# Second product of a routed layer in two parts of the tokens with 64-row tiles; four logits banks and a running sum of marks

## Chip, cores and metric

One core of a Trainium2 chip. The metric is the device time of one launch in microseconds, as the median of several runs.

## Reference, cut to what matters

Images and texts become 2176 tokens (32 x 68) of width 192; one attention layer adds to them. Then a layer with two routings follows, whose matrices are picked by token:

```python
# x: tokens after layernorm
logits_fk = (x @ W_fk + b_fk) @ emb_fk_n.T          # 128 first matrices
logits_rk = (x @ W_rk + b_rk) @ emb_rk_n.T          # 128 second matrices
w_fk, w_rk = top 4 of softmax(logits), others 0, divided by (their sum + 1e-8)
h = einsum('bsnr,bsn->bsr', einsum('bsd,ndr->bsnr', x, f_know), w_fk)    # 192 -> 128
out = einsum('bsnd,bsn->bsd', einsum('bsr,nrd->bsnd', h, r_know), w_rk)  # 128 -> 192
```

The output is the sum of `out` and the tokens before the layernorm. Everything is in float32.

## The kernel before

Engines: PE multiplies and turns (transposes), DVE is the vector engine, ACT the scalar engine, POOL GpSimd, SP issues DMAs. Each engine has its own hand-written order; semaphores join them.

**Attention (0 to 525 us).** A software pipeline over 32 pairs. SP also clears `slots_x` and `slots_g` in DRAM, 28 pieces each. The change touches this stage only in the number of pieces.

**Routing (525 to 620 us).** 17 tiles of 128 tokens, `NT = 17`. Each engine runs `t_step(i)` (L1082 PE, L1356 DVE, L838 ACT, L630 POOL), which works on tiles i to i + 3 at once. For tile i: statistics (DVE L1322, L1328), root (POOL L617 to L621), normalise (ACT L806), turn (PE L1050), copy (ACT L813), query (PE L1058, ACT L819), logits of both routings (PE L1066) into one of two banks, top 8 and their indices (DVE L1337, L1345), marks in place of the four largest logits (DVE L1353), 0/1 marks in bfloat16 (POOL L628), exponentials (ACT L827 of the four, L830 of all 128). `t_position` (PE L1068) finds for each token how many earlier ones chose the same matrix: the last row of the tile before (`last_f` times `place`, and `last_b` times its marks) plus the marks above it in its own tile (`upper_b`). ACT copies that to `place` (L836).

**Slots (620 to 724 us).** From the counts follows how many tiles of 128 rows each matrix gets. 128 main tiles (one per matrix) and 68 spill tiles (for further rows; which matrix is only known at run time, `tile_e`) make 196 tiles, in 49 groups of four. `find_slots(i)` on DVE (L1402) computes for the 8 choices of each token of tile i (four of each routing) the slot; POOL scatters the token rows to `slots_x` by indirect DMA (L644), one DMA for each of the four choices.

**First product (724 to 893 us).** For each group POOL loads 512 rows (L667), PE turns each tile (L1121), DVE copies it to `m_xT` (L1447), PE multiplies with the matrix (L1130), ACT copies the result (L860) and stores it to `slots_h` (L862). SP loads the matrices, and for spill groups reads four numbers of matrices into registers first (L425, L429). PE turns two tiles ahead of the one that it multiplies.

**Gather, sum, scatter (893 to 1068 us).** SP loads all 128 second matrices to `r_all` (L449). For each of 17 tiles POOL gathers four rows per token from `slots_h` (`fetch`, L652), DVE forms the weighted sum (`sum_back`, L1467, L1470), POOL scatters it four times to `slots_g` (`spread_hidden`, L659), two tiles behind the gathers. Four buffers; a gather into a buffer waits for its earlier sum.

**Second product (1068 to 1191 us).** The same code as the first (`multiply_tiles`, `turned_tiles`, `keep_tiles` with `r = 1`), with rows of 128 from `slots_g` and results of 192 to `slots_y`. Main tiles take their matrix from `r_all`, spill tiles (68) from a load of 96 KB each by SP. It begins when all scatters have landed.

**Output (1191 to 1284 us).** POOL gathers from `slots_y` (L652), DVE sums (L1467, L1470) and adds the residual (L1479), SP stores.

## Time and profile before

| | |
|---|---|
| median of 3 runs | 1285.9 us (1281.06 to 1293.51) |
| profiled execution, its own time | 1286.1 us |
| its span, first to last instruction | 1284.4 us |
| mean granted PE clock | 0.718 of full speed |
| busy: PE, DVE, POOL, ACT | 752.9, 752.3, 573.7, 335.5 us |

The span is cut into the stages above. "PE clock" is the granted clock as a share of 2.4 GHz; 0.50 stands for 1.2 GHz throughout. A PE row of the timeline can hold two instructions (x2). An engine's idle time is given with what ended it; on an engine that sets no pace it costs nothing.

### The profile page before, as it was taken

Reading aid. Unit: us, or ns where it says so; the run is one execution under the profiler, and the core shown is the slowest. Engines: PE = TensorE matmul, PEld = TensorE weight load, DVE = VectorE, ACT = ScalarE, POOL = GpSimd, SP = SyncE. Lnnn points to the kernel's source line nnn. Section 1 sums busy time; section 2 is a strip of 40 time slices with the busy share of each in tenths; the row PEclk is TensorE's granted clock in tenths of the full one; section 3 lists DMA queues with packets and bytes.
Section 4 is the critical chain, followed back from the end, with each engine's and each line's share of the span. In section 5 each row is a group of like instructions: output and inputs, shape, how many; then the busy total and the mean of one; then the engine's idle time right before and its main releaser. Section 6 shows DMA issues by size and latency. Waiting matters only on the chain.

```text
span 1284.4 us, 23716 instructions
## 1 busy us (share of the span) xinstructions
PE 752.9 (59%) x5467; PEld 688.3 (54%) x5467; DVE 752.3 (59%) x4632; ACT 335.5 (26%) x1109; POOL 573.7 (45%) x827
## 2 busy tenths in 40 slices
PE   4788988899898998665300389886000006986000
PEld 4788878888898886444200389886000005875000
DVE  1399999999999998233598155443111113543333
ACT  0234334333433333255200033232000003543000
POOL 3244444444444443233277511111777773221676
PEclk9878878787778555566655599899555557989555
DMA  5123222223322220100222499998911115999333
GB/s 184 31 91 125 88 103 84 104 101 125 122 106 84 85 86 8 29 19 10 61 77 78 134 327 334 321 296 289 391 58 51 51 51 196 326 333 304 115 115 102
DMA packets 86159, 179.60 MB, mean 140 GB/s; under 512 B 14480, under 2 KB 48976, under 8 KB 85936
## 3 DMA queue, kind: packets, MB, share of 16 engines
q1 hardware_dynamic: 52848, 91.29, 20.9%
q0 software_dynamic: 19104, 55.21, 13.8%
q10 hardware_dynamic: 14112, 32.12, 6.7%
q14 instruction: 70, 0.57, 0.1%
q8 instruction: 25, 0.41, 0.1%
HBM read 98.18 MB, written 80.38 MB: 139 GB/s over the span
## 4 chain that ended last, share of the span: by engine, by line
DVE 31%; PE 24%; POOL 17%; issue 15%; DMA 9%; SPq 2%; ACT 1%; DVEq 0%; POOLq 0%; ACTq 0%
DVE work L1222 13%; POOL early L652 10%; DVE top L1216 9%; PE bank L1130 9%; POOL slots_g L659 5%; PE bank L1121 4%; DMA early<-slots_g 3%; DVE s_hit L1414 3%; POOL slots_x L644 2%; DMA early<-in_f_know 1%; PE bank L1066 1%; PE bank L892 1%; PE bank L951 1%; PE bank L1058 1%; PE bank L973 1%
## 5 line engine op out<-in xcount | busy, mean ns | idle before, releaser
L1121 PE MATMUL bank<-ident,early 128*96 128x128 f32 (+1 forms) x588 | 136.4, 288 | 315.9 <-DMA early<-slots_g 186.0
L1121 PEld LDWEIGHTS bank<-ident,early 128*96 128x96 f32 (+1 forms) x588 | 84.4, 163 | 325.2 <-issue 300.9
L1447 DVE COPY m_xT<-bank 96x256 f32<-96x256 f32 (+1 forms) x392 | 139.4, 356 | 179.7 <-PE bank L1121 160.9
L860 ACT ACTIVATE m_y<-bank 128x128 f32<-128x128 f32 (+1 forms) x392 | 108.3, 304 | 455.5 <-PE bank L1130 450.5
L1222 DVE MATCH_REPLACE8 work<-top,work 102x68 f32<-102x68 f32 x1024 | 204.7, 212 | 0.0
L1130 PE MATMUL bank<-early,m_xT 96*128 96x128 f32 (+1 forms) x920 | 158.7, 294 | 0.0
L1216 DVE MAX8 top<-work 102x8 f32<-102x68 f32 x1024 | 145.4, 213 | 3.4 <-ACT tru L739 2.1
L1130 PEld LDWEIGHTS bank<-early,m_xT 96*128 96x128 f32 (+1 forms) x920 | 130.0, 200 | 2.4 <-DVE m_xT L1447 0.2
L1467 DVE TENSOR_SCALAR g_sum<-early,weights 128x128 f32<-128x128 f32 (+1 forms) x34 | 13.1, 385 | 198.3 <-DMA early<-slots_h,s_all 141.6
L892 PE MATMUL bank<-xa,early 128*96 128x144 f32 x512 | 104.6, 359 | 17.4 <-DVE early L1240 16.3
L892 PEld LDWEIGHTS bank<-xa,early 128*96 128x96 f32 x512 | 94.7, 208 | 18.9 <-issue 16.2
L973 PE MATMUL bank<-v,pT 68*68 68x17 f32 x768 | 76.6, 251 | 14.5 <-ACT pT L764 14.5
L973 PEld LDWEIGHTS bank<-v,pT 68*68 68x68 f32 x768 | 74.8, 198 | 17.1 <-ACT pT L764 17.1
L592 POOL TENSOR_TENSOR sc<-work,tru 102x544 f32<-102x544 f32 x32 | 42.6, 1333 | 91.4 <-ACT work L777 91.4
L667 POOL DMA_DIRECT2D early<-slots_x x49 | 26.4, 540 | 126.1 <-PE bank L1121 124.4
L652 POOL DMA_INDIRECT early<-slots_y,s_all x68 | 66.4, 976 | 36.3 <-issue 20.4
L652 POOL DMA_INDIRECT early<-slots_h,s_all x68 | 65.0, 956 | 38.7 <-issue 20.1
L644 POOL DMA_INDIRECT slots_x<-xn_all,s_all x68 | 66.5, 977 | 34.4 <-issue 19.2
L1222 DVE MATCH_VALUE_LOAD work<-top,work 102x8 f32 x1024 | 80.4, 78 | 0.0
L659 POOL DMA_INDIRECT slots_g<-g_sum,s_all x68 | 66.5, 978 | 20.7 <-issue 20.1
L540 POOL TENSOR_TENSOR qbd<-qk,head_mask 96x408 f32<-96x408 f32 x64 | 54.3, 868 | 28.5 <-ACT qk L726 28.5
L667 POOL DMA_DIRECT2D early<-slots_g x49 | 26.3, 539 | 82.6 <-PE bank L1121 81.0
(169 smaller groups left out, 1559.1 us busy)
## 6 DMA issues: line engine op xcount, KB each, us to landing
slots_x<-zero SPq DMA_DIRECT2D x28, 672.0 KB, 4.0
early<-slots_x POOLq DMA_DIRECT2D x49, 384.0 KB, 6.7
slots_y<-m_y ACTq DMA_DIRECT2D x49, 384.0 KB, 4.4
slots_g<-zero SPq DMA_DIRECT2D x28, 448.0 KB, 4.8
slots_h<-m_y ACTq DMA_DIRECT2D x49, 256.0 KB, 6.0
early<-slots_g POOLq DMA_DIRECT2D x49, 256.0 KB, 5.1
early<-in_f_know SPq DMA_DIRECT2D x32, 384.0 KB, 6.7
r_all<-in_r_know SPq DMA_DIRECT2D x16, 768.0 KB, 17.1
```

The costliest lines, as they stand in the source:

```text
L540: last = nc.gpsimd.tensor_tensor(qbd[:, g], qk[:, par, g, :].unsqueeze(1).to_broadcast([HALF, HH, S]), head_mask[:].unsqueeze(2).to_broadc ...
L644: nc.gpsimd.indirect_dma_start(slots_x, bass.IndirectOffsetOnAxis(s_all[:, 0, i, k:k + 1], 0), xn_all[:, i, :], None).then_inc(sem[f"sent{ ...
L652: nc.gpsimd.indirect_dma_start(g_in[:, i % DEPTH, k, 0:width], None, src, bass.IndirectOffsetOnAxis(s_all[:, r - 1, i, k:k + 1], 0)).then_ ...
L659: nc.gpsimd.indirect_dma_start(slots_g, bass.IndirectOffsetOnAxis(s_all[:, 1, i, k:k + 1], 0), g_sum[:, i % DEPTH, 0:R], None).then_inc(se ...
L860: nc.scalar.activation(buf[:, d, t, :], bank[2 + t][:, 0:width], ACT.Copy).then_inc(sem[f"m_done{r}"], 1)
L892: nc.tensor.matmul(half, wa[:, 4 * a + c, e * HALF:(e + 1) * HALF], xa[:, :, a:a + 2 * GRID - 1:2, c:c + 2 * GRID - 1:2], start=(a == 0 an ...
L973: last = nc.tensor.matmul(ps_pt[0:S, head * (HD + 1):(head + 1) * (HD + 1)], pT[:, g, h * S:(h + 1) * S], v[:, par, head, :], start=True, ...
L1121: last = nc.tensor.transpose(turn_bank[t][0:rows, c * P:(c + 1) * P], (m_x if r == 0 else m_h)[:, d, t, c:halves * rows:halves], ident[:])
L1130: last = nc.tensor.matmul(bank[2 + t][:, 0:width], m_xT[0:rows, t, c * P:(c + 1) * P], matrix, start=(c == 0), stop=(c == halves - 1))
L1216: last = nc.vector.max(top8[:, c, :], work[:, par, c, :])
L1222: last = nc.vector.match_replace(work[:, par, c, :], top8[:, c, :], work[:, par, c, :], TAKEN)
L1447: nc.vector.tensor_copy(m_xT[0:rows, t, 0:halves * P], turn_bank[t][0:rows, 0:halves * P]).then_inc(sem[f"m_xt{r}"], 1)
```

## The change

**Second product.** The tokens are cut into part 0 (tiles 0 to 6) and part 1 (tiles 7 to 16). Each part has its own slots for the second routing, in tiles of 64 rows: 128 main tiles of 64 and 56 or 80 spill tiles of 64. Two such tiles share a buffer of 128 rows, so there are 23 and 26 groups of 512 rows, 49 as before; 16 groups of each part are main, 7 and 10 are spill. PE turns 128 rows at once, DVE copies them, and PE then multiplies twice, once per half, with two matrices of `r_all`. In main groups each product has 64 columns of stationary data and writes its own 64 partitions. In spill groups both have 128 columns, of which the other half is zero, and add up in the same partitions; PE reads eight numbers of matrices into registers at the start of the group. SP loads no second matrices for spill tiles any more.

**Order.** Part 0's product begins when the scatters of tiles 0 to 6 have landed. ACT issues its row loads (`load_sums`) to a buffer of their own. On DVE the groups' copies stand in one line with the sums of tiles 7 to 16, and in part 1 with the output sums of tiles 0 to 6 (`beside`). The scatters are one tile behind the gathers (before: two). The slots of the second routing are searched tile by tile, right ahead of the tile's first sum (`find_slots(1, i)`). POOL gathers the output rows of part 0 after its last scatter, and those of part 1 after part 1's last store.

**Routing.** Four banks for logits (2, 5, 6, 7) in place of two, so they wait for `t_exped` and `t_marked` four tiles back. PE turns ahead of the logits, and ACT normalises ahead of placing. POOL keeps a running sum of the marks (`t_seen`, bfloat16), which one product with ones (`ones_b`) brings in; `last_f` times `place` is gone, and positions alternate between banks 3 and 4. The exponentials of the four largest are taken once for all tiles after the loop. The tile counts are made for three sets (first routing, second routing part 0, part 1), with 16 counted steps on DVE in place of 10.

The diff, cut to its core:

```diff
+HALVED = P // 2
+PARTS = ((0, 7), (7, NT))
+SPILLS = (SPILL,) + tuple((end - first) * P * K4 // HALVED for first, end in PARTS)
+SPILL_AT = (0, SPILLS[0], SPILLS[0] + SPILLS[1])
+PART_ROWS = ((NE + SPILLS[1]) * HALVED, (NE + SPILLS[2]) * HALVED)
...
+PART_GROUPS = (PART_ROWS[0] // (GROUP * P), PART_ROWS[1] // (GROUP * P))
+PART_MAIN = NE * HALVED // (GROUP * P)
+FIRST_GROUP = (0, PART_GROUPS[0])
...
+            return bank[(2, 5, 6, 7)[i % 4]][:, 0:2 * NE].rearrange("p (r n) -> p r n", r=2)
...
-            for j in range(MAIN, MAIN + DEPTH):
-                load_spill(1, r_know, P, j, j % DEPTH)
...
-            def load_second(j, d):
-                sp.wait_ge(sem["m_mm1"], (j - DEPTH + 1) * GROUP)
-                load_spill(1, r_know, P, j, d)
...
+                if i >= 2:
+                    pool.wait_ge(sem["t_pos"], i - 1)
+                if i >= 1:
+                    pool.wait_ge(sem["t_hot"], i)
+                    if i == PARTS[1][0]:
+
+                        nc.gpsimd.tensor_tensor(seen_before[:], t_seen[:, (i - 1) % 2, 1], t_hot[:, (i - 1) % 3, 1], ALU.add)
+                        nc.gpsimd.memset(t_seen[:, i % 2, 1], 0.0)
+                        nc.gpsimd.tensor_tensor(t_seen[:, i % 2, 0], t_seen[:, (i - 1) % 2, 0], t_hot[:, (i - 1) % 3, 0], ALU.add).then_inc(sem["t_seen"], 1)
+                    else:
+                        nc.gpsimd.tensor_tensor(t_seen[:, i % 2], t_seen[:, (i - 1) % 2], t_hot[:, (i - 1) % 3], ALU.add).then_inc(sem["t_seen"], 1)
                 pool.wait_ge(sem["t_marked"], i + 1)
-                if i >= 3:
-                    pool.wait_ge(sem["t_pos"], i - 1)
                 nc.gpsimd.tensor_scalar(t_hot[:, i % 3], t_e[:, i % 2], MARK / 2, None, ALU.is_ge).then_inc(sem["t_hot"], 1)
...
-                if i >= DEPTH - 2:
-                    spread_hidden(i - DEPTH + 2)
-            for i in range(NT - DEPTH + 2, NT):
-                spread_hidden(i)
-            for d in range(DEPTH):
-                pool.wait_ge(sem[f"spread{d}"], 16 * K4 * in_turn(d))
-            load_all_rows(1)
-
-            for d in range(DEPTH):
-                pool.wait_ge(sem[f"m_out{d}"], 2 * 16 * in_turn(d, GROUPS))
-            for i in range(NT):
-                fetch(2, i, slots_y, D)
+                if i >= 1:
+                    spread_sums(i - 1)
+            spread_sums(NT - 1)
+
+            for g, (first, end) in enumerate(PARTS):
+                for d in range(DEPTH):
+                    pool.wait_ge(sem[f"m_out{d}"], 16 * (in_turn(d, GROUPS) + in_turn(d, FIRST_GROUP[g] + PART_GROUPS[g])))
+                for i in range(first, end):
+                    fetch(2, i, slots_y[part_of(i)], D)
...
-                    nc.scalar.activation(e_all[:, i, r, :], t_top[:, i % 2, r, 0:K4], ACT.Exp, bias=t_nm[:, i % 2, r:r + 1],
-                                         accum_out=e_sum[:, i, r:r + 1])
-                for r in range(2):
-                    last = nc.scalar.activation(t_junk[:, i % 2, r, :], logits_of(i)[:, r, :], ACT.Exp, bias=t_nm[:, i % 2, r:r + 1],
+                    last = nc.scalar.activation(t_junk[:, i % 2, r, :], logits_of(i)[:, r, :], ACT.Exp, bias=t_nm[:, i, r:r + 1],
...
             def t_step(i):
                 if 0 <= i + 2 < NT:
                     t_turned(i + 2)
+                if i + 3 < NT:
+                    t_norm(i + 3)
                 if i >= 0:
                     t_placed(i)
                 if 0 <= i + 2 < NT:
                     t_query(i + 2)
-                if i + 3 < NT:
-                    t_norm(i + 3)
                 if i >= 0:
                     t_exped(i)
...
+            def load_sums(g, j):
+                d = j % DEPTH
+                if j >= DEPTH:
+                    act.wait_ge(sem["m_turn1"], (j - DEPTH + 1) * GROUP)
+                act.dma_start(m_h[:, d], slots_g[g][(j - FIRST_GROUP[g]) * GROUP * P:(j - FIRST_GROUP[g] + 1) * GROUP * P, :].rearrange("(p t) d -> p t d", p=P)).then_inc(sem[f"h_in{d}"], 16)
...
+            for g, (first, end) in enumerate(PARTS):
+                act.wait_ge(sem["summed1"], end)
+                for d in range(DEPTH):
+                    act.wait_ge(sem[f"spread{d}"], 16 * K4 * in_turn(d, end))
+                stop = FIRST_GROUP[g] + PART_GROUPS[g]
+                for j in range(FIRST_GROUP[g], FIRST_GROUP[g] + DEPTH):
+                    load_sums(g, j)
+                for j in range(FIRST_GROUP[g], stop):
+                    keep_second(g, j)
+                    if j + DEPTH < stop:
+                        load_sums(g, j + DEPTH)
...
                 pe.wait_ge(sem["t_qd"], i + 1)
-                if i >= 2:
-                    pe.wait_ge(sem["t_exped"], i - 1)
-                    pe.wait_ge(sem["t_marked"], i - 1)
+                if i >= 4:
+                    pe.wait_ge(sem["t_exped"], i - 3)
+                    pe.wait_ge(sem["t_marked"], i - 3)
                 nc.tensor.matmul(logits_of(i).rearrange("p r n -> p (r n)"), t_q[:], emb_t[:], start=True, stop=True).then_inc(sem["t_logit"], 1)
 
             def t_position(i):
 
+                at = bank[3 + i % 2][:, 0:2 * NE]
                 if i < NT:
                     pe.wait_ge(sem["t_hot"], i + 1)
+                if i >= 2:
+                    pe.wait_ge(sem["t_placed"], i - 1)
+                if i == NT:
+                    nc.tensor.matmul(bank[3 + NT % 2][:, 2 * NE:3 * NE], ones_b[:], seen_before[:], start=True, stop=True)
                 if i >= 1:
-                    pe.wait_ge(sem["t_placed"], i)
-                    nc.tensor.matmul(bank[3][:, 0:2 * NE], last_f[:], place[:, i - 1].rearrange("p r n -> p (r n)"), start=True, stop=False)
-                    last = nc.tensor.matmul(bank[3][:, 0:2 * NE], last_b[:], t_hot[:, (i - 1) % 3].rearrange("p r n -> p (r n)"),
-                                            start=False, stop=(i == NT))
+                    pe.wait_ge(sem["t_seen"], i)
+                    last = nc.tensor.matmul(at, ones_b[:], t_seen[:, i % 2].rearrange("p r n -> p (r n)"), start=True, stop=(i == NT))
                 if i < NT:
-                    last = nc.tensor.matmul(bank[3][:, 0:2 * NE], upper_b[:], t_hot[:, i % 3].rearrange("p r n -> p (r n)"),
-                                            start=(i == 0), stop=True)
+                    last = nc.tensor.matmul(at, upper_b[:], t_hot[:, i % 3].rearrange("p r n -> p (r n)"), start=(i == 0), stop=True)
                 last.then_inc(sem["t_pos"], 1)
...
+            def turn_second(j, t):
+                d = j % DEPTH
+                if t == 0:
+                    pe.wait_ge(sem[f"h_in{d}"], 16 * (j // DEPTH + 1))
+                if j >= 1:
+                    pe.wait_ge(sem["m_xt1"], (j - 1) * GROUP + t + 1)
+                nc.tensor.transpose(turn_bank[t][:, 0:P], m_h[:, d, t, :], ident[:]).then_inc(sem["m_turn1"], 1)
+            def multiply_second(j, t, matrices, spill):
+                pe.wait_ge(sem["m_xt1"], j * GROUP + t + 1)
+                if j >= 1:
+                    pe.wait_ge(sem["m_done1"], (j - 1) * GROUP + t + 1)
+                for h, matrix in enumerate(matrices):
+                    if spill:
+                        last = nc.tensor.matmul(bank[2 + t][:, 0:D], m_xT[:, t, h * P:(h + 1) * P], matrix, start=(h == 0), stop=(h == 1))
+                    else:
+                        last = nc.tensor.matmul(bank[2 + t][h * HALVED:(h + 1) * HALVED, 0:D], m_halves[:, t, h, :], matrix, start=True, stop=True)
+                last.then_inc(sem["m_mm1"], 1)
+            def second_product(g, j, matrices, spill):
+                stop = FIRST_GROUP[g] + PART_GROUPS[g]
+                for t in range(0, GROUP, AHEAD):
+                    for ahead in range(t + AHEAD, t + 2 * AHEAD):
+                        if ahead < GROUP:
+                            turn_second(j, ahead)
+                        elif j + 1 < stop:
+                            turn_second(j + 1, ahead - GROUP)
+                    for now in range(t, t + AHEAD):
+                        multiply_second(j, now, matrices[2 * now:2 * now + 2], spill)
+            pe.wait_ge(sem["r_in"], 16 * (NE // R_CHUNK))
+            for g in range(2):
                 for t in range(AHEAD):
+                    turn_second(FIRST_GROUP[g], t)
+                for jj in range(PART_GROUPS[g]):
+                    if jj < PART_MAIN:
+                        matrices = [r_all[:, jj * 2 * GROUP + e, :] for e in range(2 * GROUP)]
+                    else:
+                        at = SPILL_AT[1 + g] + (jj - PART_MAIN) * 2 * GROUP
+                        numbers = nc.values_load_multi_w_load_instructions(
+                            tile_e[0:1, at:at + 2 * GROUP], engines=[mybir.EngineType.PE], min_val=0, max_val=NE - 1,
+                            skip_runtime_bounds_check_because="tile_e is a count of matrices, cut off at NE - 1")[1]
+                        matrices = [r_all[:, bass.ds(e, 1), :].squeeze(1) for e in numbers]
+                    second_product(g, FIRST_GROUP[g] + jj, matrices, jj >= PART_MAIN)
...
+            dve.wait_ge(sem["m_mm0"], GROUPS * GROUP)
+            nc.vector.memset(m_xT[:], 0.0).then_inc(sem["halves_cleared"], 1)
+            dve.wait_ge(sem["halves_cleared"], 1)
+            def turned_second(j):
+                for t in range(GROUP):
+                    dve.wait_ge(sem["m_turn1"], j * GROUP + t + 1)
+                    if j >= 1:
+                        dve.wait_ge(sem["m_mm1"], (j - 1) * GROUP + t + 1)
+                    nc.vector.tensor_copy(m_halves[:, t], turn_bank[t][:, 0:P].rearrange("p (h s) -> p h s", h=2)).then_inc(sem["m_xt1"], 1)
...
-            turned_tiles(0, HALF, 2)
-            for i in range(NT):
+            def first_sums(i):
+                find_slots(1, i)
                 sum_back(1, i, R)
-            turned_tiles(1, P, 1)
-            for i in range(NT):
+            def beside(g, tiles, step):
+                done = 0
+                for n in range(PART_GROUPS[g]):
+                    turned_second(FIRST_GROUP[g] + n)
+                    while done < len(tiles) and (done + 1) * PART_GROUPS[g] <= (n + 1) * len(tiles):
+                        step(tiles[done])
+                        done += 1
+                assert done == len(tiles)
+            def output(i):
                 sum_back(2, i, D)
+            for i in range(*PARTS[0]):
+                first_sums(i)
+            beside(0, range(*PARTS[1]), first_sums)
+            beside(1, range(*PARTS[0]), output)
+            for i in range(*PARTS[1]):
+                output(i)
```

Rows of the order of instructions. PE in the routing loop, before (`bank5` holds logits, `bank3` positions, `bank1` queries; the name in brackets is a semaphore waited for):

```order
L1066 MATMUL bank5<-emb_t,t_q 128x256 [waits t_marked,t_exped,t_qd]
L1050 MATMUL bank0<-ident,xn_all 96x128 [waits t_xt,t_norm]
L1050 MATMUL bank0<-ident,xn_all 96x128
L1074 MATMUL bank3<-place,last_f 128x256 [waits t_placed,t_hot]
L1075 MATMUL bank3<-t_hot,last_b 128x256
L1078 MATMUL bank3<-t_hot,upper_b 128x256
L1058 MATMUL bank1<-t_xT,w_rt 128x128 [waits t_qd,t_xt]
```

PE in the routing loop, now:

```order
L1078 MATMUL bank0<-ident,xn_all 96x128 [waits t_xt,t_norm]
L1078 MATMUL bank0<-ident,xn_all 96x128
L1094 MATMUL bank2<-emb_t,t_q 128x256 [waits t_marked,t_exped,t_qd]
L1107 MATMUL bank4<-t_seen,ones_b 128x256 [waits t_seen,t_placed,t_hot]
L1109 MATMUL bank4<-t_hot,upper_b 128x256
L1086 MATMUL bank1<-t_xT,w_rt 128x128 [waits t_qd,t_xt]
```

The turn moved ahead of the logits, and one product of the positions is gone.

PE in a main group of the second product, before (`bank7`, `bank0` hold turned rows, `bank3`, `bank4` results):

```order
L1121 MATMUL bank7<-ident,early 128x128 [waits m_xt1]
L1130 MATMUL bank3<-r_all_49,m_xT 128x192 [waits m_done1,m_xt1]
L1121 MATMUL bank0<-ident,early 128x128 [waits m_xt1,m_in3]
L1130 MATMUL bank4<-r_all_49,m_xT 128x192 [waits m_done1,m_xt1]
L1121 MATMUL bank1<-ident,early 128x128 [waits m_xt1]
```

PE in the same place now:

```order
L1181 MATMUL bank6<-ident,m_h 128x128 [waits m_xt1]
L1181 MATMUL bank7<-ident,m_h 128x128 [waits m_xt1]
L1192 MATMUL bank2<-r_all_49,m_xT 64x192 [waits m_done1,m_xt1]
L1192 MATMUL bank2<-r_all_49,m_xT 64x192
L1192 MATMUL bank3<-r_all_49,m_xT 64x192 [waits m_done1,m_xt1]
L1192 MATMUL bank3<-r_all_49,m_xT 64x192
```

Turns come in pairs, and each tile has two products.

DVE beside part 0's product now, from the last copy of a group to the sum of tile 7 (before, these copies began after the last sum, and the search lay ahead of the first product):

```order
L1533 COPY m_xT<-bank7 128x2x64 [waits m_mm1,m_turn1]
L1475 SCALAR_TENSOR_TENSOR s_over<-place,base 128x128
L1477 TENSOR_TENSOR s_at<-s_over,place 128x128 [waits slot_steps1]
L1480 SCALAR_TENSOR_TENSOR s_hit,s_f<-iota_e,idf,s_at 128x128 [waits slot_steps1]
L1480 SCALAR_TENSOR_TENSOR s_hit,s_f<-iota_e,idf,s_at 128x128 x3
L1484 SCALAR_TENSOR_TENSOR s_i<-idf,s_f 128x4 [waits slot_steps1]
L1487 TENSOR_SCALAR s_i<-s_i 128x4 [waits slot_steps1]
L1488 TENSOR_SCALAR s_i<-s_i 128x4
L1489 TENSOR_SCALAR s_i<-s_i 128x4
L1491 ISA s_i<-s_i 128x8 [waits slot_steps1]
L1493 ISA s_all<-s_i 128x8 [waits slot_steps1]
L1550 TENSOR_SCALAR g_sum<-early,weights 128x128 [waits spread3,got3,slots_known1]
```

Search and sum of a tile now stand between two groups' copies on DVE.

## Rows read from the trace of the kernel before

**Rows 1.** Busy time by stage: us, busy of each engine (count), PE clock, DMA share, GB/s
```profile
525.00:620.00 95.00, 55.77 (x196) 40.36 (x197) 34.57 (x228) 44.61 (x186) 31.17 (x67) 0.61 0.07 19
...
724.00:893.00 169.00, 143.61 (x1176) 138.92 (x1176) 82.35 (x196) 53.53 (x196) 26.40 (x49) 0.94 0.95 300
893.00:1068.00 175.00, 0.00 (x0) 0.00 (x0) 23.42 (x68) 0.00 (x0) 131.52 (x136) 0.50 0.36 128
1068.00:1191.00 123.00, 98.16 (x588) 86.89 (x588) 57.01 (x196) 54.80 (x196) 26.35 (x49) 0.92 0.90 305
1191.00:1284.40 93.40, 0.00 (x0) 0.00 (x0) 35.05 (x85) 0.00 (x0) 66.35 (x68) 0.51 0.37 105
```
**Rows 2.** Costliest groups, POOL's indirect DMAs
```profile
L652 POOL DMA_INDIRECT early<-slots_h,s_all x68 | 65.0, 956 | 38.7 <-issue 20.1
...
L659 POOL DMA_INDIRECT slots_g<-g_sum,s_all x68 | 66.5, 978 | 20.7 <-issue 20.1
```
**Rows 3.** Timeline, the first gathers of the two last gather stages
```profile
894.08 1.02 POOL L652 DMA_INDIRECT early<-slots_h,s_all  x1 [18.27 <-DMA slots_h<-m_y]
...
1191.55 1.00 POOL L652 DMA_INDIRECT early<-slots_y,s_all  x1 [15.90 <-DMA slots_y<-m_y]
```
**Rows 4.** Timeline of one routing step: start us, us, engine, line
```profile
575.08 0.67 PE L1066 MATMUL bank<-emb_t,t_q 128*128 128x256 f32 x2 [2.19 <-issue]
...
577.39 0.27 POOL L621 TENSOR_SCALAR t_mv<-t_mv 128x1 f32<-128x1 f32 x1
...
578.43 0.54 ACT L806 ACTIVATE xn_all<-t_h,t_mv 128x192 f32<-128x192 f32 x1
...
580.02 0.19 ACT L830 ACTIVATION_READ_ACCUMULATOR t_junk<-bank,t_nm 128x1 f32 x1
...
580.32 1.19 PE L1066 MATMUL bank<-emb_t,t_q 128*128 128x256 f32 x2 [2.19 <-issue]
```
**Rows 5.** Source view of the logits' line: ns min/median/max, first and last start
```profile
L1066 PE MATMUL bank<-emb_t,t_q x34: 379/634/795, 532.5 to 619.3; 128*128 128x256 f32 x34
```
**Rows 6.** Groups by form, POOL in the routing stage
```profile
L628 POOL TENSOR_SCALAR t_hot<-t_e 128x256 bf16<-128x256 f32 x16 | 13.8, 864 | 5.8 <-DVE t_e L1353 4.6
```
**Rows 7.** DMA issues: KB each, median us to landing
```profile
early<-slots_g POOLq DMA_DIRECT2D x49, 256.0 KB, 5.1
...
slots_g<-g_sum,s_all POOLq DMA_INDIRECT x68, 2.3
```
**Rows 8.** The chain of waits, hits of two slot searches: start us, us
```profile
632.33 2.28 DVE s_hit L1414 x16
636.38 2.31 DVE s_hit L1414 x16
```
**Rows 9.** Groups by form, DVE's sums, gathers of width 192 and 128
```profile
L1470 DVE SCALAR_TENSOR_TENSOR g_sum<-early,weights,g_sum 128x192 f32<-128x192 f32 x51 | 21.4, 419 | 1.8
L1470 DVE SCALAR_TENSOR_TENSOR g_sum<-early,weights,g_sum 128x128 f32<-128x128 f32 x51 | 18.0, 352 | 1.8
```
**Rows 10.** Timeline of the second product, turns and a product
```profile
1074.76 0.42 PE L1121 MATMUL bank<-ident,early 128*128 128x128 f32 x1
...
1075.62 0.42 PE L1121 MATMUL bank<-ident,early 128*128 128x128 f32 x1
...
1078.76 0.27 PE L1121 MATMUL bank<-ident,early 128*128 128x128 f32 x1
...
1078.87 0.49 PE L1130 MATMUL bank<-r_all,m_xT 128*128 128x192 f32 x2
...
1079.20 0.27 PE L1121 MATMUL bank<-ident,early 128*128 128x128 f32 x1
```
**Rows 11.** Timeline of the second product, PE after a rest
```profile
1165.68 0.33 PE L1121 MATMUL bank<-ident,early 128*128 128x128 f32 x1 [2.61 <-DMA early<-in_r_know]
...
1169.64 0.32 PE L1121 MATMUL bank<-ident,early 128*128 128x128 f32 x1
```
**Rows 12.** Source view of SP's register loads: ns min/median/max
```profile
L425 SPq TENSOR_LOAD <-tile_e x34: 295/305/1231, 822.0 to 1179.8; - x34
```

367 lines of the change are left out of this document (185 added, 182 removed).

## The prediction

> **What bounds the kernel now.** I read the table by stages first, then the first and last rows of each stage, then the rows of the engine that paces it, and the order of the instructions last. The profiled execution has a span of 1284.4 us and took 1286.1; the runs have a median of 1285.9, so a sum made against the profile needs no shift.
>
> The table [rows 1] shows that the stages change hands. In 525 to 620 (routing) no engine is full: PE 56 of 95 us, ACT 45, DVE 35, POOL 31. That is a ring of waits. In 893 to 1068 (gather rows of the first product, sum, scatter the sums) POOL issues 136 indirect DMAs and PE does nothing. In 1068 to 1191 (second product) PE is busy 98 of 123 us at a mean clock of 0.92 while DMA is at 0.90 and 305 GB/s: transfers pace it. In the last 93 us POOL issues 68 gathers and PE rests again. An indirect DMA is 0.96 to 0.98 us [rows 2] and 0.30 us pass before the next, so a tile's four take 5.1 us; 136 take 174 us, from 894.1 [rows 3] to 1068, and 68 take 87 us from 1191.55 [rows 3]. So from 893 on POOL's queue and the transfers of the product take turns, and the change lets them overlap.
>
> **Routing.** One step: logits start at 575.08, DVE takes peaks and then the statistics of a later tile, POOL takes the root and ends at 577.66, 2.58 us after the logits, ACT normalises at 578.43 to 578.97, four exponentials with their read-outs follow to 580.22, and the next logits start at 580.32 [rows 4], because they wait for `t_exped` two tiles back. The first and last logits are 532.5 and 619.3 [rows 5]: 86.8 over 16 steps, 5.4 us each. With four banks that wait is gone; PE turns before the logits, and ACT normalises before placing. What is late next is another ring: logits to end of POOL's root 2.58 us, 0.1 to ACT, normalise 0.54, place about 0.38, query 0.37, 0.1 to PE: 4.1 us, and 0.5 more where PE is at its low clock. I take 4.3. The running sum gives POOL one more operation a step; the nearest row is the mark itself, 0.86 us [rows 6], and with two of them and the root of about a microsecond POOL's step is under 3. The product with `last_f` goes from PE. So 16 x (5.4 - 4.3) = 18 us off. Bounds: 6 us if the new sum got into the ring whole (0.7 a step), 24 us at 3.9 a step. The count of tiles has six more short DVE operations (about 1 us), and the first slots come about 1 us earlier, since half the search moved away; these cancel. After that POOL's 68 scatters pace, as before.
>
> **Gather, sum and scatter, with part 0 beside them: +30 us.** POOL now goes 8 batches of gathers and 7 of scatters before part 0 is complete: 15 x 5.1 = 76 us. Landing 2.3, issue on ACT 0.4 and the load's 5.1 [rows 7] make it 84 us after the start. From here DVE has 23 groups and 10 tiles in one line, 2.3 groups a tile, and POOL waits in its own queue for `summed1` of the tile before: everything behind that scatter waits with it.
> - A DVE tile costs the slot search plus the sum. Two searches at once now take 636.38 - 632.33 = 4.05 us, of which eight hits are 2.28 [rows 8]; with half of the hits and narrower operands about 2.9. The sum is four operations of about 0.35, with small gaps 1.5 [rows 9]. Together 4.4 us.
> - A group on PE: at the high clock (2.4 GHz) a tile comes every 1079.20 - 1078.76 = 0.44 us, at the low one (1.2 GHz) every 0.86 (1074.76 to 1075.62) [rows 10]. It is one instruction of 128 columns and two of 192, so the product is three quarters: 0.33 or 0.65. Now each tile has the turn and two products: 0.77 us, a group 3.06; at the low clock 1.5 and 6.0. The bound from below is that the second product costs nothing (1.74 a group), from above that it costs a whole tile again (3.5 a group, 22 us more over 49 groups).
> - While DVE works on its tile, PE still has two tiles of products queued, 1.3 us, and then rests some 3 us. So a tile's period is 2.3 x 3.06 + 4.4 - 1.3 = 10.1 us at the high clock, level with POOL's 10.2. But a rest has a price. After one of 2.6 us at 1165.68 the turns become long again, 0.42 us, and the first shorter one is at 1169.64 [rows 10, 11]. Some 3.5 us at half speed lose 1.75 us of each period: 11.9. I take 11.5.
> - The stage: 84 + 10 x 11.5 + last scatter 5.1 = 204, against 174 now: 30 us more. About half is the late start (tile 7's sum stands behind three groups that begin only then), half the period.
>
> The turns use the whole array and the main products half of its columns each, four switches a main group. No row here has such a switch. Its price lies between nothing and what a turn takes, a quarter of 0.44, 0.11 us: at most 0.44 a group, 14 us over the 32 main groups. I take nothing, as the nearest rows, turn after product, show no gap [rows 10]. TensorEngine Tiling (Array Packing), Key Properties, in the Trainium skill says that changing the tiling mode drains the engine; by that rule the sum would lie towards 1258, and no run shown here can tell.
>
> **Second part: -18 us.** 26 groups x 3.06 = 80. Ten of them begin with a register load by PE itself: on SP it takes 0.30 us, at most 1.23 [rows 12], so 4 us, up to 12. Seven output tiles stand in DVE's line, five operations of up to 0.42 [rows 9], with gaps 2.3 us each, of which PE's queue hides 1.3: with some waiting 8. Both ends (scatter landing, load, last copy, store landing) 13. That is 105 against 1191.55 - 1068 = 123. The DMA floor is lower: 256 KB in [rows 7] and half as much again out are 640 KB a group, 2.15 us at 305 GB/s [rows 1], 56 us for 26 groups, and the 68 loads of matrices from SP are gone. DVE's copies, 0.3 us each, stay behind PE. What was hidden behind transfers before, PE's own pace, is the limit now.
>
> **Last gathers: -36 us.** Seven tiles are fetched beside part 1; ten remain, 28 indirect DMAs fewer at 1.28 us [rows 2]. The tail behind the last one stays.
>
> Sum: -18 + 30 - 18 - 36 = -42, so 1286 - 42 = 1244 us. The work that hides these transfers is the matmul line itself; if it is cut short nothing comes back, since POOL's and DVE's lines then set the pace.
>
> **Rivals.**
> 1. The two half-column products run beside each other. They write different partitions of one bank and use different columns. For it: nothing in their waits separates them. Against it: no row shows two matmuls at once, and the spilled groups use all columns. A main group would cost 1.74 at the high clock, and transfers 2.15. Part 0's main groups then keep up with POOL (2.3 x 1.74 + 3.1 = 7.1 against 10.2), the stage ends some 16 us late instead of 30, and part 1 is 16 x 2.15 + 10 x 3.06 + 25 = 90: -18 + 16 - 33 - 36 = -71, or 1215 us. TensorEngine Tiling (Array Packing), Key Properties, in the Trainium skill says that tiles of the array work in parallel; by that rule this rival would be the likely one. The rows show each product as two instructions, one behind the other, also where the next is ready [rows 10]; so I hold it below the forecast.
> 2. Slower: PE stays at its low clock through both parts. The place is PE's rest of about 3 us in each period while DVE searches slots. In the first product, with hardly a rest, the clock was 0.94; in routing, with a gap in each step, 0.61 [rows 1]. If the group costs g, the two stages and the gathers change by 10 x (2.3g + 3.1) + 89 - 174 + 26g + 25 - 123 - 36, which with routing's -18 is 49g - 206. It turns slower at g = 4.2, that is with 39% of the group's work done at the low clock; in full it is 49 x 6.0 - 206 = +88, 1374 us. At g = 4.4, the mean if PE is at the low clock just under half the time, 1296 us.
> 3. The change does in the product what it says and the routing ring does not shorten, because POOL's root, with its extra sum, paces it as before. Only 6 us come from there: 1256 us. Against it: POOL is busy 31 of 95 us there [rows 1].
>
> **How the numbers follow.** Forecast as worked out 0.52, rival 1 0.25, rival 2 0.10, rival 3 0.13. The forecast's own bounds: the period between 10.2 and 13 us (-13, +15), register loads up to +8, routing -6 or +12. The likeliest case alone is 1222 to 1275. With rival 1 below and the mild form of rival 2 above I give 1210 to 1286. A change of 1% is about what a measurement of this kernel tells from none. Faster by over 1% is nearly all of the forecast, and rivals 1 and 3: 0.85; within 1% 0.06, the upper ends of the forecast and the mildest of rival 2; slower 0.09.
>
> **What would show it.** Right: logits 4.1 to 4.6 us apart; POOL's scatter of tile 7 waiting some 20 us for its sum, later ones 1 to 2 us each; the stage from the first gather to the last scatter about 204 us; the time from last scatter to the first gather of tile 7 about 105 us; ten tiles of gathers at 5.1 us at the end; PE busy in nearly all of part 1. Wrong: a second product of the same tile starting before the first ended (rival 1); turns of 0.42 us throughout the groups (rival 2); logits still over 5 us apart (rival 3); indirect DMAs clearly longer than 0.98 us beside DVE's copies; or main groups dearer than spilled ones, which would be the cost of the switch.

## The result, and the profile after

The changed kernel takes 1201.85 us (median of 10 runs, 1198.19 to 1206.13) against 1285.09 for the kernel before in the same runs: a ratio of 0.9348, 95% interval 0.9316 to 0.9379. I forecast 1244 us and gave 1210 to 1286; the time lies below that range. Rival 1 said 1215. The profiled execution has a span of 1201.2 us.

First the change by stage. The stages are cut at the first gather, at POOL's first DMA behind the last scatter, and at the first gather that needs the second product's last results.

| | forecast | before | after | change |
|---|---|---|---|---|
| span's start to the first gather | -18 | 894.1 [rows 3] | 873.0 | -21 |
| from there to POOL's first DMA behind the last scatter | +30 | 174.2 | 188.0 | +14 |
| second part, to the gathers that wait for it | -18 | 123.3 | 82.3 | -41 |
| from there to the end of the span | -36 | 92.9 | 57.9 | -35 |

The kernel before has this row at the second cut; the changed one goes on with the gather at 1060.99, shown further down:
```profile
1068.30 2.21 POOL L667 DMA_DIRECT2D early<-slots_g  x4 [1.56 <-DMA slots_g<-g_sum,s_all]
```
The sum is -83, as the two spans say. Two of my four terms hold within 3 us. The two with the second product in them were too dear by 16 and 23 us.

The busy time by stage of the changed kernel, to be read against [rows 1] (stretch; us; busy us of PE, PE's weight loads, DVE, ACT and POOL with counts; PE clock, DMA share, GB/s):
```profile
525.00:601.00 76.00, 50.43 (x165) 33.58 (x165) 34.29 (x226) 33.17 (x126) 40.92 (x84) 0.50 0.08 23
...
873.00:1061.00 188.00, 76.65 (x460) 52.51 (x460) 83.63 (x416) 29.14 (x92) 132.19 (x137) 0.67 0.55 190
...
1061.00:1143.00 82.00, 71.41 (x520) 53.27 (x520) 37.41 (x139) 31.65 (x104) 26.55 (x28) 0.94 0.77 260
```
PE now has 77 us of work where it had none, and POOL's busy time there is unchanged (131.5 before, 132.2 now). The second part has PE busy 71 of 82 us.

**Routing.** Its rows in the timeline, against [rows 4], and the logits' own line, against [rows 5]:
```profile
575.26 1.22 PE L1094 MATMUL bank<-emb_t,t_q 128*128 128x256 f32 x2
...
578.11 0.27 POOL L621 TENSOR_SCALAR t_mv<-t_mv 128x1 f32<-128x1 f32 x1
578.34 0.67 POOL L635 TENSOR_TENSOR t_seen<-t_seen,t_hot 128x256 bf16<-128x256 bf16 x1
578.48 0.55 ACT L811 ACTIVATE xn_all<-t_h,t_mv 128x192 f32<-128x192 f32 x1 [2.31 <-POOL t_mv L621]
578.93 0.36 ACT L838 ACTIVATE place<-bank 128x256 f32<-128x256 f32 x1
...
579.08 0.66 PE L1078 MATMUL bank<-ident,xn_all 128*96 128x128 f32 x2 [1.32 <-ACT xn_all L811]
...
579.19 0.35 ACT L824 ACTIVATE t_q<-bank,rt_b 128x128 f32<-128x128 f32 x1
...
579.60 0.80 PE L1094 MATMUL bank<-emb_t,t_q 128*128 128x256 f32 x1
```
```profile
L1094 PE MATMUL bank<-emb_t,t_q x34: 631/634/796, 532.1 to 600.5; 128*128 128x256 f32 x34
```
These logits are 4.34 us apart (575.26 to 579.60); over the 16 steps the mean is 4.28 (532.1 to 600.5), against 5.43 before. Root, normalise, place, query and logits follow one another as forecast; the turn of the next tile, which waits for the normalising (579.08), also stands ahead of the logits. And the running sum (0.67 us) stands behind the root, outside the ring.

**The product.** A main group and a spilled one, in part 1 (start, us):
```profile
1071.50 0.44 PE L1181 MATMUL bank<-ident,m_h 128*128 128x128 f32 x2
1071.87 0.87 PE L1192 MATMUL bank<-r_all,m_xT 128*64 128x192 f32 x8
1072.67 0.44 PE L1181 MATMUL bank<-ident,m_h 128*128 128x128 f32 x2
...
1110.89 0.38 PE L1181 MATMUL bank<-ident,m_h 128*128 128x128 f32 x2
1111.11 1.47 PE L1190 MATMUL bank<-r_all,m_xT 128*128 x8
1112.41 0.38 PE L1181 MATMUL bank<-ident,m_h 128*128 128x128 f32 x2
```
Two turns and the products of two tiles repeat every 1.17 us in a main group and every 1.52 in a spilled one. So a main group is 2.34 us and a spilled one 3.04. My 3.06 is right for the spilled form only. The profile shows each product as two instructions, so the x8 of a row are the four products of two tiles. Cut off at 1072.0 and 1072.1 (main), and at 1111.2 and 1111.3 (spilled), the same rows show how many instructions had begun by then:
```profile
1071.87 0.38 PE L1192 MATMUL bank<-r_all,m_xT 128*64 128x192 f32 x2
...
1071.87 0.55 PE L1192 MATMUL bank<-r_all,m_xT 128*64 128x192 f32 x4
...
1111.11 0.33 PE L1190 MATMUL bank<-r_all,m_xT 128*128 x1
...
1111.11 0.49 PE L1190 MATMUL bank<-r_all,m_xT 128*128 x2
```
The modelled end moves by 0.16 to 0.17 us a row in both, but half-column instructions come two to a step. That was the sign that I had named for rival 1.

**POOL beside part 0.** PE's first turn, the wait that follows it, and the change to the results' gathers:
```profile
955.23 1.09 PE L1181 MATMUL bank<-ident,m_h 128*128 128x128 f32 x4 [87.71 <-DMA m_h<-slots_g]
```
```profile
967.66 0.99 POOL L671 DMA_INDIRECT slots_g<-g_sum,s_all  x1 [11.73 <-issue]
...
988.08 0.99 POOL L671 DMA_INDIRECT slots_g<-g_sum,s_all  x1 [0.30 <-issue]
...
998.34 0.99 POOL L671 DMA_INDIRECT slots_g<-g_sum,s_all  x1 [0.31 <-issue]
...
1060.99 0.98 POOL L664 DMA_INDIRECT early<-slots_y,s_all  x1 [0.30 <-issue]
...
1143.32 0.94 POOL L664 DMA_INDIRECT early<-slots_y,s_all  x1 [39.37 <-DMA slots_y<-m_y]
```
PE starts 82.3 us after the first gather (forecast 84). POOL waits 11.7 us for tile 7's sum where I said some 20. From there the scatters of one tile and the next are 10.2 to 10.4 us apart with 0.30 between instructions, as they were before the product began: its line is full, and the groups fit beside it.

### The profile page after: what moved, and what is told of

Same layout as the page of the kernel before. It is cut to its first block, busy times and chain, and to the rows that moved or that the text cites. A ratio compares the mean times of both kernels' runs of the same rounds, so it can differ in the third digit from the quotient of the medians.

```text
span 1201.2 us, 23743 instructions
## 1 busy us (share of the span) xinstructions
PE 788.4 (66%) x5829; PEld 692.6 (58%) x5829; DVE 760.8 (63%) x4775; ACT 329.3 (27%) x1042; POOL 556.6 (46%) x795
## 3 DMA queue, kind: packets, MB, share of 16 engines
q0 software_dynamic: 15184, 42.36, 11.2%
q10 hardware_dynamic: 21168, 44.97, 10.7%
## 4 chain that ended last, share of the span: by engine, by line
DVE 30%; PE 28%; POOL 17%; issue 14%; DMA 7%; ACT 2%; SPq 1%; DVEq 1%; POOLq 0%; ACTq 0%
DVE work L1284 13%; DVE top L1278 9%; POOL early L664 6%; PE bank L1158 6%; POOL slots_x L656 5%; POOL slots_g L671 4%; PE bank L1150 3%; PE bank L1190 3%; PE bank L1192 2%; PE bank L1181 2%; PE bank L920 2%; DMA early<-in_f_know 2%; PE bank L979 1%; PE bank L1094 1%; PE bank L1001 1%
## 5 line engine op out<-in xcount | busy, mean ns | idle before, releaser
L1516 DVE COPY m_xT<-bank 96x256 f32<-96x256 f32 x196 | 82.3, 420 | 121.5 <-PE bank L1150 119.1
L1150 PE MATMUL bank<-ident,early 128*96 128x128 f32 x392 | 78.2, 282 | 114.5 <-DMA early<-slots_x 95.4
L1150 PEld LDWEIGHTS bank<-ident,early 128*96 128x96 f32 x392 | 55.0, 170 | 119.0 <-issue 113.0
L1158 PE MATMUL bank<-early,m_xT 96*128 96x128 f32 x784 | 122.1, 279 | 0.0
L890 ACT ACTIVATE m_y<-bank 128x192 f32<-128x192 f32 x196 | 60.8, 331 | 211.5 <-PE bank L1192 164.7
L920 PE MATMUL bank<-xa,early 128*96 128x144 f32 x512 | 104.3, 358 | 17.4 <-DVE early L1302 16.3
L1181 PE MATMUL bank<-ident,m_h 128*128 128x128 f32 x196 | 46.0, 323 | 101.1 <-DMA m_h<-slots_g 100.5
L861 ACT ACTIVATE m_y<-bank 128x128 f32<-128x128 f32 x196 | 53.5, 277 | 207.8 <-PE bank L1158 204.9
L1533 DVE COPY m_xT<-bank 128x128 f32<-128x128 f32 x196 | 46.7, 286 | 96.6 <-PE bank L1181 96.6
L1158 PEld LDWEIGHTS bank<-early,m_xT 96*128 96x128 f32 x784 | 104.9, 195 | 0.2 <-DVE m_xT L1516 0.2
L920 PEld LDWEIGHTS bank<-xa,early 128*96 128x96 f32 x512 | 94.2, 207 | 18.8 <-issue 16.3
L664 POOL DMA_INDIRECT early<-slots_y,s_all x68 | 65.0, 957 | 68.0 <-DMA slots_y<-m_y 39.4
L1181 PEld LDWEIGHTS bank<-ident,m_h 128*128 128x128 f32 x196 | 24.6, 156 | 124.3 <-issue 105.1
L1001 PEld LDWEIGHTS bank<-v,pT 68*68 68x68 f32 x768 | 71.1, 189 | 19.0 <-ACT pT L769 19.0
```

Of the source, the lines that this page charges most:

```text
L664: nc.gpsimd.indirect_dma_start(g_in[:, i % DEPTH, k, 0:width], None, src, bass.IndirectOffsetOnAxis(s_all[:, r - 1, i, k:k + 1], 0)).then_ ...
L890: nc.scalar.activation(m_y[:, d, t, :], bank[2 + t][:, 0:D], ACT.Copy).then_inc(sem["m_done1"], 1)
L920: nc.tensor.matmul(half, wa[:, 4 * a + c, e * HALF:(e + 1) * HALF], xa[:, :, a:a + 2 * GRID - 1:2, c:c + 2 * GRID - 1:2], start=(a == 0 an ...
L1001: last = nc.tensor.matmul(ps_pt[0:S, head * (HD + 1):(head + 1) * (HD + 1)], pT[:, g, h * S:(h + 1) * S], v[:, par, head, :], start=True, ...
L1150: last = nc.tensor.transpose(turn_bank[t][0:HALF, c * P:(c + 1) * P], m_x[:, d, t, c:D:2], ident[:])
L1158: last = nc.tensor.matmul(bank[2 + t][:, 0:R], m_xT[0:HALF, t, c * P:(c + 1) * P], m_w[0:HALF, d, t, c * R:(c + 1) * R], start=(c == 0), s ...
```

## The experiments

Theory A is rival 1 with a price: the two half-column products of a tile run beside each other in the array, and each change between full and half columns costs something. Theory B is its rival: the products run one behind the other, and only their weight loads are shorter. Each batch had its own runs of the kernel before (medians 1287.7 to 1290.7), so I compare ratios; 0.001 is 1.3 us. The changed kernel's is 0.9348.

**All columns for all groups.**
```
-                    second_product(g, FIRST_GROUP[g] + jj, matrices, jj >= PART_MAIN)
+                    second_product(g, FIRST_GROUP[g] + jj, matrices, True)
```


> The main groups take the spilled groups' form: 128 columns padded with zeros, two products added up in one bank region. Theory A (in the changed kernel the two 64-column products of a tile run beside each other in the array, less a price for the switch between full and half columns): two tiles go from 1.17 us to the spilled groups' 1.52, a group from 2.34 to 3.04, so 16 groups give +11 us in part 1 and 0 to +11 in part 0, which stands beside the indirect DMAs: 1213 us (1211 to 1224). Theory B (only the shorter weight loads of 64 columns make the main groups cheap, the products themselves run one behind the other) expects the same here; this run gives the size. If the main groups are cheaper for a third reason (matrices known at build time, no register loads): no change, 1202.

Measured 1212.8 us, 0.9403 (0.9353 to 0.9453). The two-tile period is 1.52 us, in main groups too; part 1, from the first gather of part 0's results to the first one that needs part 1's, takes 90.0 us for 82.3. That is +7.7 where the products alone give +11. The first gather to the last scatter is 189.8 us for 186.8. This run says more than I asked of it: every group costs what my forecast had taken, and the kernel still takes 1213 us and not 1244. Two steps of PE beside the gathers, and the clock in them:
```profile
986.75 1.57 PE L1190 MATMUL bank<-r_all,m_xT 128*128 128x192 f32 x8 [1.83 <-DVE m_xT L1533]
...
994.89 1.57 PE L1190 MATMUL bank<-r_all,m_xT 128*128 128x192 f32 x8 [1.78 <-DVE m_xT L1533]
```
```profile
978.58:1015.00 36.42, 28.77 (x182) 27.43 (x183) 23.70 (x119) 11.44 (x36) 27.39 (x28) 1.00 0.70 215
```
Between the two rows lie two groups, 6.08 us, and one tile on DVE, which costs PE the other 2.06 us. I come back to this below.

**Same instructions, same columns.**
```
-   ... matmul(bank[2 + t][h * HALVED:(h + 1) * HALVED, 0:D], m_halves[:, t, h, :], ...
+   ... matmul(bank[2 + t][0:HALVED, h * D:(h + 1) * D], m_halves[:, t, h, :], ...
```


> Both 64-column products of a main tile write the same 64 rows of the bank, in two ranges of its columns, so they need the same half of the array; instructions, sizes and weight loads are those of the changed kernel, and the second half of each tile's rows does not reach the output. Theory A: eight instructions 0.16 us apart are 1.30 us, with turns 0.22 and a switch 0.15 two tiles take 1.67, a group 3.34; part 1 +16 us, part 0 0 to +10: 1218 us (1215 to 1230), above the run with full columns. Theory B: weight loads are as short as before, so nothing changes: 1202 us (1199 to 1205).

Measured 1223.5 us, 0.9484 (0.9421 to 0.9548). Main groups in part 1 of this kernel:
```profile
1087.21 0.44 PE L1181 MATMUL bank<-ident,m_h 128*128 128x128 f32 x2
1087.58 1.51 PE L1192 MATMUL bank<-r_all,m_xT 128*64 128x192 f32 x8
1089.03 0.44 PE L1181 MATMUL bank<-ident,m_h 128*128 128x128 f32 x2
```
Nothing but the place of the result differs, and the eight instructions take 1.45 us from their start to the next turn instead of 0.80. The period is 1.82, even longer than with full columns. Part 1 is 98.6 us, +16.3. Theory A said +16, from a period of 1.67; the period is longer than that, and waits of the changed kernel, counted further down, took up most of the rest. Theory B falls: it had no change.

The rows give the price of a switch too. From turn to product it is 0.37 us in main groups and 0.22 in spilled ones, so 0.15 on the way to half columns. Eight instructions in 1.30 us are 0.163 each in a spilled pair; four such steps are 0.65 in a main one, and 0.80 pass before the next turn: 0.15 on the way back. 0.22 + 0.65 + 2 x 0.15 = 1.17, the period. The run with both products in the same half has the same two differences, 0.37 for 0.22 and 1.45 for 1.30. A main group has four switches, 0.6 us; my bound of 0.44 was too low. TensorEngine Tiling (Array Packing), Key Properties, in the Trainium skill has both halves: tiles of the array work in parallel, and changing the mode drains the engine. This trace agrees with both, at 0.15 us a change.

**Half the switches.** PE turns the next group's four tiles, then takes four products.
```
-                for t in range(0, GROUP, AHEAD):
-                    for ahead in range(t + AHEAD, t + 2 * AHEAD):
+                for t in range(0, GROUP, GROUP):
+                    for ahead in range(t + GROUP, t + 2 * GROUP):
...
-                    for now in range(t, t + AHEAD):
+                    for now in range(t, t + GROUP):
...
-                for t in range(AHEAD):
+                for t in range(GROUP):
                     turn_second(FIRST_GROUP[g], t)
```


> PE turns the four tiles of the next group in a row and then takes the four tiles' products, in place of two and two, so a main group has two switches between full and half columns and not four. If a switch costs 0.12 to 0.15 us: main group 2.34 to 2.05 to 2.1, 16 groups of part 1 give -4 us, part 0 is paced by POOL: 1198 us (1196 to 1200). If switches cost nothing: 1202. If the copies on DVE come too late for this order (turns then wait for copies that wait for products): 1203 to 1208.

Measured 1210.9 us, 0.9388 (0.9335 to 0.9441): not faster, and by the ratios 5 us slower, with intervals that overlap. In the traces part 1 is 86.9 us for 82.3.
```profile
1086.01 0.65 PE L1181 MATMUL bank<-ident,m_h 128*128 128x128 f32 x4 [0.50 <-DMA m_h<-slots_g]
1086.60 1.52 PE L1192 MATMUL bank<-r_all,m_xT 128*64 128x192 f32 x16
1089.15 0.66 PE L1181 MATMUL bank<-ident,m_h 128*128 128x128 f32 x4 [1.03 <-DMA m_h<-slots_g]
```
The work is shorter, 1089.15 - 1.03 - 1086.01 = 2.11 us for 2.34, but the rows are now wanted half a group sooner and come late. My third case blamed DVE's copies; this run shows the row loads.

**Earlier loads, and both.** ACT issues a load ahead of a group's copies:
```
+                    if j + DEPTH < stop:
+                        load_sums(g, j + DEPTH)
                     keep_second(g, j)
-                    if j + DEPTH < stop:
-                        load_sums(g, j + DEPTH)
```


> ACT issues the load of the rows four groups on ahead of a group's copies and not behind them; two and two turns as in the changed kernel. The waits of PE for rows inside part 1 (about 2 us beside the one at its start) go: 1200 us (1198 to 1202). If the load is late for its bandwidth, not for its issue, nothing changes.

> Four turns, then four products, as in e10, with the loads issued earlier as in e11. In e10 a main group without waits was turns 0.59 and products 1.44, 2.03 us for 2.34, but rows came 0.5 to 1.2 us late in most groups. If only the issue was late: main groups 2.05, 1197 us (1195 to 1201). If the transfers themselves are the limit at this pace (rows in and results out share the DMA engines with the gathers): the waits stay, 1205 us or more.

Alone: 1202.7 us, 0.9309 (0.9286 to 0.9332). Two waits of PE for rows inside the main groups (0.49 us at 1091.57 and 1.01 at 1094.98 in the changed kernel) are gone and part 1 is 80.5 us; by the medians nothing changes, by the ratios it gains 5 us, and the intervals touch, so the size stays open. With four turns: 1207.4 us, 0.9347 (0.9321 to 0.9373), no gain over the changed kernel. Neither of my cases: the waits for rows went, and then DVE's copies do hold this order up (part 1 is 82.4 us, against 80.5 with two and two). Turns of a main and of a spilled group:
```profile
1085.02 0.86 PE L1181 MATMUL bank<-ident,m_h 128*128 128x128 f32 x4
...
1087.26 0.86 PE L1181 MATMUL bank<-ident,m_h 128*128 128x128 f32 x4
...
1115.99 0.94 PE L1181 MATMUL bank<-ident,m_h 128*128 128x128 f32 x4
...
1119.50 0.95 PE L1181 MATMUL bank<-ident,m_h 128*128 128x128 f32 x4
```
Main groups are 2.24 us apart (2.80 where DVE has an output tile) and spilled ones 3.51, 0.47 more than with two and two. In this order the fourth turn needs a copy that itself needs the last product before these turns. Ten spilled groups give back 4.7 us, more than 16 main groups gain (1.6).

**Tiles ahead of groups.** In part 0, DVE takes a tile's search and sum before the copies of a group (part 1 unchanged).
```
                 for n in range(PART_GROUPS[g]):
+                    while g == 0 and done < len(tiles) and done * PART_GROUPS[g] <= n * len(tiles):
+                        step(tiles[done])
+                        done += 1
                     turned_second(FIRST_GROUP[g] + n)
```


> DVE takes each tile's search and sum ahead of the groups' copies in part 0 and not behind them. My forecast put the late start to tile 7's sum standing behind groups whose rows come late: then POOL's wait of 11.7 us at the scatter of tile 7 falls to 2 us or less, all else keeps its pace of 10.2 us a tile: 1192 us (1190 to 1195). Rival: part 0's products are the longer line from there on, and end as late as before or later because tiles now stand ahead of them: 1200 to 1206.

Measured 1195.3 us, 0.9258 (0.9205 to 0.9311), 12 us below the changed kernel by the ratios and 7 by the medians; in the traces it is 12 from the first gather to the end of the span. POOL's wait at tile 7 is gone (1.8 us are left at the next), the first gather to the last scatter is 176.0 us for 186.8. Part 0's results then come 4.3 us late for POOL, so both of my cases hold in part.

**No overlap.** Part 0's product starts behind all scatters.
```
-                act.wait_ge(sem["summed1"], end)
+                act.wait_ge(sem["summed1"], NT)
```
(and the same for the landed scatters; on DVE all sums come before part 0's copies)

> Part 0's product starts only when all sums have been scattered; nothing else changes, and its 23 groups then stand alone between the last scatter and the gathers of its results. The gather stage loses POOL's wait of 11.7 us at tile 7 (187 to 175), then 16 groups at 2.34, 7 at 3.04 and ends of 13 make 72 us that nothing covers: 1202 - 12 + 72 = 1262 us (1255 to 1270). Rival: indirect DMAs and product disturb each other when they run together (they share the DMA engines), so apart each is faster: below 1250.

Measured 1258.5 us, 0.9756 (0.9702 to 0.9811). First gather to last scatter 174.7 us, then 71.1 until the results' first gather. Its row for that stretch:
```profile
1051.00:1122.00 71.00, 61.72 (x460) 44.25 (x460) 22.46 (x92) 27.63 (x92) 1.03 (x2) 0.91 0.66 220
```
The overlap is worth 71 less the 12 us wait that it brings, and part 1 is 4.9 us longer with it (82.3 for 77.5): 54, where the medians say 57 and the ratios 52. And 186.8 in the changed kernel is these 174.7, the wait of 11.7 and 0.4: the product beside them does not slow the indirect DMAs. The rival falls.

**Two banks for logits again.**
```
-            return bank[(2, 5, 6, 7)[i % 4]] ...
+            return bank[(2, 5)[i % 2]] ...
...
-                if i >= 4:
-                    pe.wait_ge(sem["t_exped"], i - 3)
+                if i >= 2:
+                    pe.wait_ge(sem["t_exped"], i - 1)
```


> The changed kernel with the logits in two banks again, so the logits of a tile wait for the exponentials and marks two tiles back; everything else of the change stays. If the waits for the bank were what held routing at 5.4 us a step, the two exponentials left behind the query (about 0.4 us each) come back into the ring: step 4.34 to 5.1, 16 steps are +12 us: 1214 us (1209 to 1217). Rival: the shorter step came from the new order on ACT and PE or from the exponentials taken out; then no change, 1202.

Measured 1215.9 us, 0.9427 (0.9364 to 0.9491); logits at 572.07 and
```profile
576.81 0.21 ACT L832 ACTIVATION_READ_ACCUMULATOR t_junk<-bank,t_nm 128x1 f32 x1
...
577.13 0.76 PE L1094 MATMUL bank<-emb_t,t_q 128*128 128x256 f32 x1 [0.61 <-issue]
```
A step is 5.06 us, and the logits start right behind the last read-out, as in [rows 4]. Over the loop the logits take 79.1 us (537.6 to 616.7), against 68.4 in the changed kernel and 86.8 before. So the banks carry 10.7 of the 18.4 us, with the rest of the change in place. How the other 7.7 divide between the exponentials of the four largest, the sum of marks and the orders was not told apart.

**The old order of a routing step.** ACT normalises behind place and query, PE turns behind the logits (the two moves of the change taken back together).

> The changed kernel with the old order of a routing step: ACT normalises behind place and query, PE turns behind the logits; four banks stay. My forecast read the ring as root, normalise, place, query, logits on ACT; with the normalising taken behind the query the ring could even be shorter, but the next turn comes later. I expect little: step 4.3 to 4.6, 1204 us (1200 to 1209). Rival: the order is what bought the step, 5 us or more again, 1214.

Measured 1197.4 us, 0.9291 (0.9236 to 0.9346): 7 us below the changed kernel by the ratios and 4 by the medians, with intervals that overlap. The loop settles it: first to last logits are 61.4 us (537.4 to 598.8) for 68.4. One step:
```profile
567.66 0.54 ACT L811 ACTIVATE xn_all<-t_h,t_mv 128x192 f32<-128x192 f32 x1
567.82 1.22 PE L1094 MATMUL bank<-emb_t,t_q 128*128 128x256 f32 x2 [0.46 <-ACT t_q L824]
...
568.83 0.63 PE L1078 MATMUL bank<-ident,xn_all 128*96 128x128 f32 x2
...
569.50 0.38 ACT L818 ACTIVATE t_xT<-bank 96x256 f32<-96x256 f32 x1 [0.61 <-PE bank L1078]
...
569.94 1.22 PE L1086 MATMUL bank<-t_xT,w_rt 96*128 96x128 f32 x4
...
571.19 0.37 ACT L824 ACTIVATE t_q<-bank,rt_b 128x128 f32<-128x128 f32 x1 [0.88 <-PE bank L1086]
571.46 0.54 ACT L811 ACTIVATE xn_all<-t_h,t_mv 128x192 f32<-128x192 f32 x1
571.61 0.80 PE L1094 MATMUL bank<-emb_t,t_q 128*128 128x256 f32 x1 [0.46 <-ACT t_q L824]
```
3.79 us here for 4.34, on average 3.84 for 4.28. With the old order the root and the normalising leave the ring: the turn takes rows that were ready at 568.20 (567.66 + 0.54), and logits, turn, copy, product and query alone go round. In the changed kernel the turn ahead of the logits waits for the normalising, and so for the root. So this part of the change costs 0.44 us a step on average, 7.0 us in all. Which of the two moves it is was not told apart.

**Nine and eight tiles.**
```
-PARTS = ((0, 7), (7, NT))
+PARTS = ((0, 9), (9, NT))
```


> Nine tiles in part 0 and eight in part 1, in place of seven and ten. POOL's line is full from the first gather on except for one wait, so part 0's product (25 groups, about 65 us of PE at the high clock, and 8 tiles of DVE work beside it) should still end with the last scatter. Then part 1 has two spilled groups fewer (2 x 3.04 = 6 us) and two tiles of gathers fewer stand behind it (10 us): 1186 us (1183 to 1191). Rival: part 0 starts 20 us later and ends by as much too late: 1196 to 1206.

Measured 1210.7 us, 0.9374 (0.9315 to 0.9433). The end came as forecast (part 1 76.0 us, last gathers 39.4 for 49.4), but first gather to last scatter took 205.8 for 186.8. My 1186 was wrong; the rival had the mechanism, and its range of 1196 to 1206 was too low as well. Two scatters beside part 0:
```profile
1021.97 0.99 POOL L671 DMA_INDIRECT slots_g<-g_sum,s_all  x1 [2.63 <-DVE g_sum L1553]
...
1033.07 0.99 POOL L671 DMA_INDIRECT slots_g<-g_sum,s_all  x1 [1.21 <-DVE g_sum L1553]
```
A tile every 11.1 to 13.9 us with a wait for its sum. 25 groups beside 8 tiles are 3.1 a tile. The three groups between these two scatters are 7.0 us, so a tile on DVE costs PE 4.1 here, more than the 2.1 with all columns: PE rests 2.5 us and not 1.8, and behind some of these rests it runs at its low clock. The line of groups and tiles, not POOL's, is the longer one here. With 2.3 groups a tile, 2.3 x 2.34 + 4.1 = 9.5, it was just the shorter.

**The versions that follow from this.** Nine and eight tiles, tiles ahead of groups in part 0, and the searches of the second routing all done beside the first nine sums, where DVE has time (cut to its core):
```
             def first_sums(i):
-                find_slots(1, i)
                 sum_back(1, i, R)
+                if i < PARTS[0][1]:
+                    for late in range(NT * (i + 1) // (PARTS[0][1] + 1), NT * (i + 2) // (PARTS[0][1] + 1)):
+                        find_slots(1, late)
```


> Nine and eight tiles, sums ahead of the groups in part 0, and all slot searches of the second routing done beside the first nine tiles. In the run with nine and eight alone POOL waited 14.5 us at the start of part 0 and 1 to 3 us at each scatter behind it, 31 us in all, since DVE's line (3.1 groups at 2.4 us and a tile of 4.2) was longer than POOL's 10.2. With 2.0 a tile on DVE the line is 9.4, so POOL's full line of 174 us is back: 1211 - 30 = 1181 us (1176 to 1187). If the groups themselves are later than that (PE's clock low beside sparse work): 1190 to 1200.

> The run before with the old order in routing (e6: step 3.8 us, -8 us there) and the earlier loads of rows: 1181 - 7 - 2 = 1172 us (1167 to 1180).

The first took 1178.0 us, 0.9133 (0.9103 to 0.9163), with 174.9 us from first gather to last scatter. The second, with the old routing order and the earlier loads, took 1170.5 us, 0.9084 (0.9049 to 0.9120). It beats both kernels, the changed one by 34 us by the ratios. The first of the two also settles how the indirect DMAs fare beside the product: from 988 to 1049 the DMA share is 0.80 with the product and it is 0.33 over the whole stage in the run with no overlap; the stage takes 174.9 and 174.7 us. In it POOL waits for part 0 only between these two:
```profile
1042.85 0.95 POOL L671 DMA_INDIRECT slots_g<-g_sum,s_all  x1 [0.30 <-issue]
1049.43 0.97 POOL L664 DMA_INDIRECT early<-slots_y,s_all  x1 [5.62 <-DMA slots_y<-m_y]
```

## Why the prediction missed

The sum was 42 us too dear. Two steps failed, both in what the second product costs PE, and the run with all columns tells them apart: there every group has my price, 3.04 us for 3.06, and the kernel takes 1213 us. So the larger part of the miss, about 31 us, is not the price of a group.

**First step: what a pause costs PE.** The prediction has "So a tile's period is 2.3 x 3.06 + 4.4 - 1.3 = 10.1 us", and with 1.75 us for a slow clock behind each rest it took 11.5; for part 1 it has "so 4 us, up to 12" for the register loads and "with some waiting 8" for the output tiles. With groups at that very price, a tile on DVE costs PE 2.1 us where the sum has 4.4 - 1.3 + 1.75 = 4.85. DVE's tile is as long as I said (4.15 us, from 990.40 to 994.55), but PE's queue hides half of it, and the granted clock stays at 1.00 in the rows shown above. In the changed kernel, with its shorter main groups, PE rests 2.5 us and the slow clock follows some of the rests, so the term for it was not wrong in kind; POOL's line covered it. The line of groups and tiles is 2.3 x 3.04 + 2.1 = 9.1 us a tile, POOL's 10.2 sets the pace, and the stage is 13 of my 16 us shorter (191 for 204). Part 1 of that run has no wait of PE for rows, for DVE or for a register load from 1082.68 to its end: 90.0 us for my 105. The loads, which are long,
```profile
L1215 PEldq TENSOR_LOAD <-tile_e x17: 590/1296/1889, 1018.4 to 1135.0; - x17
```
and the output tiles are 12 of these 15 us. The two ends are the rest, and that is two errors against each other: they take 8 us and not 13, but PE's first steps run at its low clock (0.52 granted from 1064.9 to 1071.5 in the changed kernel), 3 us that the sum had at nothing.

**Second step: the price of a main group.** "Now each tile has the turn and two products: 0.77 us, a group 3.06" holds for spilled groups (3.04) and not for main ones (2.34), whose half-column products run beside each other. It was in the text as rival 1, with a chance of 0.25. I held it low because [rows 10] show each product as two instructions one behind the other; but those all need the same columns, so they could not speak on it. Its worth is the difference between the two runs, 3 us beside the gathers and 7.7 in part 1 by the traces, 7 us in all by the ratios. In part 1 16 main groups at 0.70 less are 11.2; the changed kernel loses 3.9 of them again to waits that the longer groups hide: 1.6 for rows, 0.65 ahead of the first spilled group (a row load or the first register load, not told apart), and four of 0.4 for copies behind output tiles. The time of rival 1, 1215 us, is no sign for it: a kernel without its mechanism takes 1213. Its sign is in the rows and in the run with the same columns. Rival 1 gave 90 us for part 1, where 82.3 were measured, since it kept the loads and the output tiles.

Term by term:

- **Second part, -18 forecast, -41 measured.** 15 us by the first step, 8 by the second.
- **Beside the gathers, +30 forecast, +14 measured.** 13 us by the first step, 3 by the second. The start (84 us, 82.3 measured) was right. The wait at tile 7 is 11.7 us for 20, and 14.9 with all columns; its mechanism is shown by the run with tiles ahead of groups.
- **Routing, -18 forecast, -20 measured** (first scatter of slots 616.7 for 636.4). A step is 4.28 us on average where I took 4.3, with the ring that I named. That the two moved steps lengthen this ring I did not see: I read them as part of the gain.
- **Last gathers, -36 forecast, -35 measured.** As worked out: 28 gathers fewer.
- **The switch.** Taken at 0, bounded at 0.44 us a group; by the rows 0.6. It is the difference between 1.74, rival 1's group, and 2.34.
- **Rival 2** is there in small. After a rest of 4.24 us the eight instructions of two tiles take 1.55 us and not 0.87:
```profile
1013.71 1.55 PE L1192 MATMUL bank<-r_all,m_xT 128*64 128x192 f32 x8 [4.24 <-DVE m_xT L1533]
```
  But the mean clock from 955 to 1061 is 0.81, and POOL's full line covers the rest. **Rival 3** falls with the step of 4.28 us.
- **The range.** The bounds that I gave for the likeliest case add up to 1225 and 1279, not to 1222 and 1275; it changes nothing here.

## What to carry to other kernels

When a product is cut into halves that use different columns or rows of PE's array, price it both ways, one behind the other and beside each other, and count the changes of mode as a term of their own; rows of full-size products say nothing on it. A pause of another engine is not lost in full to the one that waits: ask how much work it still has queued, and do not add a term for each pause. Here such terms were the larger error. Run the kernel once with the price that the forecast took: it tells a wrong price from a wrong sum. Where two engines' lines run beside each other, write down both periods: here a part's split, the order of sums and copies, and one search moved early decided which line was the longer. The order of sums and copies was worth 12 us by itself, and the three together 28 by the ratios; the split alone gained nothing. Where an order is changed along with a wait, follow the ring once more for the order alone: the wait was the gain here, and the order took some of it back.

## What the runs showed of the hardware that I had not expected

- Of two fp32 products of 64 columns into different halves of a bank's partitions, one instruction each begins in a step of 0.163 us; with both in the same half, 1.45 us pass for 0.80. A change between full and half columns costs about 0.15 us each way.
- PE's own register loads of 0.6 to 1.9 us (median 1.3) did not hold up its matmuls: spilled pairs stay 1.52 us apart from 1110.89 to 1136.75. The one gap that may be a load's is 0.58 us, ahead of the first spilled group of part 1.
- 136 indirect DMAs kept their pace beside a product: 174.9 us with it, at a DMA share of 0.80 where both run, and 174.7 without.
